# Flamingo-style gated attention with a sparse expert stage: the attention's engine orders are rewritten

## The chip, the cores and the metric

One core of a Trainium2 chip runs the whole program. The metric is the device time of that core in microseconds (us), from the first to the last instruction of an execution with what lies around it; lower is better. The engines are TensorE (PE: matmuls; PEld is its weight load), VectorE (DVE), ScalarE (ACT), GpSimd (POOL) and SyncE (SP, which only issues DMAs here). They run their own instruction lists and meet at semaphores.

## What is computed

`x` is 8 x 112 tokens of 512, `ctx` 8 x 375 rows of 128. With H = 16 heads:

```python
h = layernorm(x)
q = rope((h @ Wq.T per head) @ w_kc_q)            # 8*112 x 384 per head
kv_r = rope(ctx)                                  # 8 x 375 x 128
scores = (q @ W_qr) @ (kv_r @ W_kr).T             # per head
ctx_c = softmax(scores) @ kv_r
x = x + tanh(g_xattn) * concat_h(ctx_c @ w_kc_kv.T) @ Wo.T
x = x + tanh(g_ffn) * sum_e gate_e * (silu(silu(y @ w1) @ w2) @ w3)   # y = layernorm(x), top 4 of 8 experts
```

All in float32 accuracy: a matrix that enters a large product is split into a rounded part ("hi", made by ScalarE) and the rest ("lo", made by VectorE, for weights by GpSimd), and the product is three matmuls (`three_pass`, lines 34 to 36).

## The kernel before, in words

`build_attention` runs first, `build_experts` after it. The attention has one list of instructions per engine, written out by hand: each engine's block is a Python loop over the heads that calls small helpers, each helper waits on its semaphores and issues one or a few instructions. What stands behind a waiting instruction on its engine waits too.

**Start.** SyncE loads `x` in four pieces, then the query tables `cos_q`, `sin_q`, head 0's small weights (`load_gm`), head 1's large ones (`load_qc`), the context tables and the context `kvr` in two halves (lines 213 to 222). VectorE makes statistics and normalizes even tiles, ScalarE odd ones; TensorE transposes them (`turn_row`); `x_high`, `x_low` split them.

**A head h** (group j = h // 4, place k = h % 4). TensorE: `q_head(h, c)` makes 128 query columns in `bank_q[c]` for the half c of the tokens (four parts of three matmuls); `latents(h, c)` makes 3 blocks of 128 rotated later; `g_product(h)` multiplies `wqr` and `wkr` into G in `bank_m`; `m_product(h)` multiplies `wkv` and `wo` into M, also in `bank_m`; `score_query(h, c)` multiplies the rotated queries by G into `u` (4 heads are kept). The query rotation: ScalarE copies halves (`swap`) into `turned`, GpSimd multiplies by the sine (`sine`, line 244), VectorE multiplies by the cosine (`cosine_part`, 505) and adds (`add_sine`, the rope sums, 513). GpSimd also makes the low parts of the weights two heads ahead (`low_part`, 235 and 237).

**The context** (8 chunks, one per batch entry) is rotated once, in group 0: chunks 0 and 1 by VectorE (its `rotate_context`, 466 to 477), chunks 2 to 7 by GpSimd (246 to 257, two per head), VectorE adds the halves (`add_context`, 482). TensorE transposes each chunk (`turn_context`, 650) into the banks of `kv_bank`; `kv_high` and `kv_low` (486) split them.

**After every fourth head** (k = 3) a loop over 8 batch entries b and 4 heads hh runs: `scores` (three matmuls), `row_max` (522), `exp` (352), `invert_sum` (526), GpSimd's product with the reciprocal (278), `turn` (transpose, 713), `pT_high`, `pT_low` (530), `attend` into `bank_m`, `context_high`, `context_low` (536), and `project` with M, for 7 token tiles ("chunks"), summed into `acc` by VectorE (`accumulate`, 541). The four scores of batch entry 0 are made before the loop, from `u`. Between them lie a few pieces of the next head. The seventh chunk's sum is left to the next head 4j (lines 575 and 576):

```python
for i in range(QC):
    cosine_part(h, 1, i)
    add_sine(h, 0, i)
if j and k == 0:
    accumulate(j - 1, NT - 1)
for i in range(QC):
    add_sine(h, 1, i)
```

and TensorE's `q_head(h + 1, 0)`, which overwrites that bank, waits for it (`acc_ready`, line 770).

**Experts.** After a barrier: second layernorm, routing, then a loop over experts, in which TensorE runs at full load.

## Time and profile before

| what | value |
|---|---|
| median of 3 runs | 1387.68 us (1387.06 to 1388.19) |
| the profiled execution's own time | 1383.28 us |
| its span | 1381.2 us |
| PE busy | 1278.1 us, 93% |
| DVE, ACT, POOL busy | 715.2, 655.0, 379.6 us |
| mean granted TensorE clock | 0.959 of full speed |

Two lines of the page show the span in 40 slices of 34.5 us: the busy share of TensorE in tenths, and the clock that it was granted, in tenths of full speed.

```profile
PE   5878989898989899966999999999999999999996
PEclk9898999999999999957999999999999999999998
```

The attention fills the first 17 slices, the experts the rest; between them lies the second layernorm with the routing. A timeline row reads: start, duration, engine, line, operation, output <- inputs, shape, count, and in brackets the idle time before it with what ended it. A matmul's duration includes its way through the array; the distance of two starts is what it costs. `_hi`, `_lo` are the two parts of a matrix.

### The profile page before, as it was taken

Reading aid. Unit: us, or ns where it says so; the run is one execution under the profiler, and the core shown is the slowest. Engines: PE = TensorE matmul, PEld = TensorE weight load, DVE = VectorE, ACT = ScalarE, POOL = GpSimd, SP = SyncE. Lnnn points to the kernel's source line nnn. Section 1 sums busy time; section 2 is a strip of 40 time slices with the busy share of each in tenths; the row PEclk is TensorE's granted clock in tenths of the full one; section 3 lists DMA queues with packets and bytes.
Section 4 is the critical chain, followed back from the end, with each engine's and each line's share of the span. In section 5 each row is a group of like instructions: output and inputs, shape, how many; then the busy total and the mean of one; then the engine's idle time right before and its main releaser. Section 6 shows DMA issues by size and latency. Waiting matters only on the chain.

```text
span 1381.2 us, 17823 instructions
## 1 busy us (share of the span) xinstructions
PE 1278.1 (93%) x5985; PEld 1064.1 (77%) x5986; DVE 715.2 (52%) x1265; ACT 655.0 (47%) x1245; POOL 379.6 (27%) x354
## 2 busy tenths in 40 slices
PE   5878989898989899966999999999999999999996
PEld 4667867787678667854878889989899888898885
DVE  4886748765876576555442344434434344343432
ACT  4566546645664566432343344444444444444432
POOL 2783347434642554231101100111001110111011
PEclk9898999999999999957999999999999999999998
DMA  5100001000100000063343343453534434444232
GB/s 187 54 27 28 1 27 54 28 1 28 54 28 0 28 14 1 0 241 107 114 138 70 121 137 76 136 122 121 153 76 134 119 97 133 95 137 129 84 121 46
DMA packets 44553, 112.74 MB, mean 82 GB/s; under 512 B 5988, under 2 KB 13022, under 8 KB 44504
## 3 DMA queue, kind: packets, MB, share of 16 engines
q1 hardware_dynamic: 36296, 93.76, 20.9%
q0 software_dynamic: 7488, 17.83, 6.7%
q8 instruction: 27, 0.44, 0.1%
q10 hardware_dynamic: 720, 0.53, 0.1%
q14 instruction: 22, 0.18, 0.0%
HBM read 97.94 MB, written 14.16 MB: 81 GB/s over the span
## 4 chain that ended last, share of the span: by engine, by line
PE 54%; DVE 1%; DMA 1%; issue 0%; POOL 0%; SPq 0%; ACT 0%; ACTq 0%; POOLq 0%; DVEq 0%
PE bank_h L34 13%; PE bank_h L36 12%; PE bank_h L35 12%; PE bank_y L34 4%; PE bank_y L35 4%; PE bank_y L36 4%; PE bank_t L1340 1%; PE bank_t L1350 1%; PE bank_t L1311 1%; PE bank_h L1318 0%; DMA iota<-in_iota 0%; DMA xg<-xn_rows,idx_next 0%; PE bank_t L1357 0%; SPq L1031 0%; PE bank_y L1350 0%
## 5 line engine op out<-in xcount | busy, mean ns | idle before, releaser
L1284 DVE TENSOR_TENSOR h_lo<-h_full,h_hi 128x512 fp32r<-128x512 f32 x128 | 88.6, 692 | 366.6 <-ACT h_hi L1132 366.6
L1131 ACT ACTIVATE h_full<-bank_h 128x512 f32<-128x512 f32 x128 | 76.6, 599 | 304.0 <-PE bank_h L36 304.0
L34 PE MATMUL bank_h<-h_hi,w_hi 128*128 128x512 f32 (+1 forms) x512 | 198.0, 387 | 0.0
L36 PE MATMUL bank_h<-h_hi,w_lo 128*128 128x512 f32 (+1 forms) x512 | 195.0, 381 | 0.0
L35 PE MATMUL bank_h<-h_lo,w_hi 128*128 128x512 f32 (+1 forms) x512 | 194.5, 380 | 0.0
L1212 DVE TENSOR_TENSOR w_lo<-raw,w_hi 128x1024 fp32r<-128x1024 f32 x128 | 155.3, 1224 | 30.6 <-ACT w_hi L1106 30.6
L1081 POOL DMA_INDIRECT out_x<-y_sb,idx x32 | 50.5, 1579 | 343.4 <-ACT y_sb L1144 343.4
L1106 ACT ACTIVATE w_hi<-raw 128x1024 fp32r<-128x1024 f32 x132 | 138.4, 1063 | 13.0 <-DMA raw<-in_units 13.0
L244 POOL TENSOR_TENSOR turned<-turned,sin_q 128x448 f32<-128x448 f32 x96 | 121.8, 1293 | 77.5 <-ACT turned L331 77.5
L278 POOL TENSOR_TENSOR probs<-probs,rinv 112x375 f32<-112x375 f32 x128 | 103.7, 813 | 140.6 <-DVE rinv L526 140.6
L1072 POOL DMA_INDIRECT xg<-xn_rows,idx_next x36 | 38.2, 1060 | 325.6 <-DVE idx_next L1236 317.4
L352 ACT ACTIVATE probs<-bank_b,nmax 112x375 f32<-112x375 f32 x128 | 73.5, 575 | 85.9 <-DVE nmax L522 85.9
L36 PEld LDWEIGHTS bank_h<-h_hi,w_lo 128*128 128x128 f32 x512 | 96.1, 188 | 16.9
L35 PEld LDWEIGHTS bank_h<-h_lo,w_hi 128*128 128x128 f32 x512 | 96.2, 188 | 15.3
L34 PEld LDWEIGHTS bank_h<-h_hi,w_hi 128*128 128x128 f32 x512 | 96.2, 188 | 15.0
L34 PE MATMUL bank_y<-w_hi,h_hi 128*128 128x512 f32 x256 | 103.4, 404 | 3.0 <-DVE w_lo L1212 3.0
L34 PE MATMUL bank_h<-xT_hi,w_hi 128*128 128x512 f32 (+1 forms) x256 | 101.9, 398 | 2.4 <-issue 2.4
L35 PE MATMUL bank_y<-w_lo,h_hi 128*128 128x512 f32 x256 | 101.5, 396 | 0.0
L36 PE MATMUL bank_y<-w_hi,h_lo 128*128 128x512 f32 x256 | 101.4, 396 | 0.0
L35 PE MATMUL bank_h<-xT_lo,w_hi 128*128 128x512 f32 (+1 forms) x256 | 98.0, 383 | 0.0
L36 PE MATMUL bank_h<-xT_hi,w_lo 128*128 128x512 f32 (+1 forms) x256 | 97.9, 382 | 0.0
L513 DVE TENSOR_TENSOR roped<-roped,turned 128x448 f32<-128x448 f32 x96 | 88.7, 960 | 0.0
(230 smaller groups left out, 2647.4 us busy)
## 6 DMA issues: line engine op xcount, KB each, us to landing
raw<-in_units SPq DMA_DIRECT2D x132, 512.0 KB, 3.5
wo<-in_wo SPq DMA_DIRECT2D x16, 256.0 KB, 2.8
wq_raw<-in_wq SPq DMA_DIRECT2D x15, 256.0 KB, 3.1
wc_raw<-in_wc SPq DMA_DIRECT2D x15, 192.0 KB, 3.3
out_x<-acc SPq DMA_DIRECT2D x1, 1792.0 KB, 12.1
xn_rows<-xn SPq DMA_DIRECT2D x1, 1792.0 KB, 12.7
acc<-in_x SPq DMA_DIRECT2D x3, 512.0 KB, 6.7
wqr<-in_wqr SPq DMA_DIRECT2D x16, 96.0 KB, 2.3
```

Of the source, the lines that this page charges most:

```text
L34: mm(out, lhs_hi, rhs_hi, start=first, stop=False)
L35: mm(out, lhs_hi, rhs_lo, start=False, stop=False)
L36: return mm(out, lhs_lo, rhs_hi, start=False, stop=last)
L244: pool.tensor_tensor(v, v, sin_q[:, i:i + 1, :].to_broadcast([P, B // 2, S]), ALU.mult).then_inc(sine_ready, 1)
L278: pool.tensor_tensor(probs[:, hh, :], probs[:, hh, :], rinv[:, hh:hh + 1].to_broadcast([S, L]), ALU.mult).then_inc(prob_ready, 1)
L352: nc.scalar.activation(probs[:, hh, :], score_bank(b, hh)[0:S, 0:L], ACT.Exp, bias=nmax[:, hh:hh + 1], accum_out=rowsum[:, hh:hh + 1]).the ...
L513: v.tensor_tensor(roped[:, c, i, :], roped[:, c, i, :], turned[:, c, i, :], ALU.add).then_inc(rope_ready, 1)
L1081: pool.indirect_dma_start(sum_rows, bass.IndirectOffsetOnAxis(ap=idx[:, i:i + 1], axis=0), y_sb[:, i, :], None, compute_op=ALU.add).then_i ...
L1106: nc.scalar.activation(w_hi[:, u % RING, :], raw[:, u % RAW, :], ACT.Copy).then_inc(unit_hi, 1)
L1131: nc.scalar.activation(h_full[:, m % 2, :], bank_h[m % 3][:, :], ACT.Silu)
L1212: v.tensor_tensor(w_lo[:, u % RING, :], raw[:, u % RAW, :], w_hi[:, u % RING, :].bitcast(F32), ALU.subtract).then_inc(unit_lo, 1)
L1284: v.tensor_tensor(h_lo[m // FK][:, m % FK, 0:CAP], h_full[:, m % 2, 0:CAP], h_hi[m // FK][:, m % FK, 0:CAP].bitcast(F32), ALU.subtract).th ...
```

## The change

Only `build_attention` changes, and nothing of what is computed.

1. *Start.* ScalarE makes a dummy square root right at its beginning and the two tanh only after the last normalization, so its list has two table loads in the attention instead of three (square root, tanh; the one before the first exponential is gone). It loads head 0's large weights before the gates. VectorE makes the low parts of tiles 0 to 3 before it scales and normalizes tiles 4 and 6; `q_high(0, 1)`, `q_low(0, 1)` move behind half of the copies and three cosine products; `g_product(0)` moves ahead of `latents(0, 1)`. SyncE loads the context tables and chunks 0 and 1 right behind `x`, and head 1's weights, the query tables and head 0's small weights behind these.
2. *Context.* GpSimd rotates all eight chunks, the first two before the low part of head 1's weights; VectorE only adds, two chunks a head. Four buffers instead of two. Chunks 4 and 5 are transposed in head 2, between the halves of the score query, chunks 6 and 7 in head 3, one before the first score and one behind the second. The banks change so that `bank_m` is not among them.
3. *Chunk sum.* `accumulate(j - 1, NT - 1)` moves ahead of the cosine products of the second half.
4. *Last heads of a group.* `row_max` and `invert_sum` of batch entry 0 stand between the rope sums of the second half. `m_product` moves from inside the loop to before the third score; two of the four parts of `q_head(h + 1, 1)` to before the fourth score. `w_high` and GpSimd's `low_part` for two heads ahead move from this place into batch entries 3 and 4 of the loop.
5. *Last heads of all.* M of heads 14 and 15 is made in `bank_q[0]` and `bank_q[1]`, both in head 15, and waits for the last queries' low part instead of G's copy.

```diff
-        kv_bank = [bank_b[1], bank_b[2], bank_b[1], bank_b[2], bank_q[1], bank_m, bank_q[1], bank_m]
+        kv_bank = [bank_b[1], bank_b[2], bank_b[1], bank_b[2], bank_b[1], bank_b[2], bank_q[1], bank_q[1]]
+        def m_bank(h):
+            return bank_q[h - (H - 2)] if h >= H - 2 else bank_m
...
@@ GpSimd
             low_part(0)
+            pool.wait_ge(table_loaded, 32)
+            for b in range(KV_EARLY):
+                rotate_context(b)
             low_part(1)
...
+                for b in range(B):
+                    for hh in range(HQ):
+                        pool.wait_ge(inv_ready, HQ * (B * j + b) + hh + 1)
+                        pool.tensor_tensor(probs[:, hh, 0:L], probs[:, hh, 0:L], rinv[:, hh:hh + 1].to_broadcast([S, L]), ALU.mult).then_inc(prob_ready, 1)
+                    if b == 4 and h + 2 < H:
+                        low_part(h + 2)
@@ ScalarE, in the loop over batch entries
+                    if b == 3 and h + 2 < H:
+                        w_high(h + 2)
@@ VectorE
                 for i in range(QC):
                     cosine_part(h, 0, i)
+                if h == 0:
+                    q_low(0, 1)
+                if j and k == 0:
+                    accumulate(j - 1, NT - 1)
                 for i in range(QC):
                     cosine_part(h, 1, i)
                     add_sine(h, 0, i)
-                if j and k == 0:
-                    accumulate(j - 1, NT - 1)
...
-                        rotate_context(0)
-                        rotate_context(1)
+                    if j == 0:
+                        add_context(2 * k)
+                        add_context(2 * k + 1)
...
-                for hh in range(3):
-                    row_max(j, 0, hh)
+                row_max(j, 0, 0)
+                add_sine(h, 1, 0)
+                row_max(j, 0, 1)
+                add_sine(h, 1, 1)
+                invert_sum(j, 0, 0)
+                row_max(j, 0, 2)
+                add_sine(h, 1, 2)
+                invert_sum(j, 0, 1)
+                invert_sum(j, 0, 2)
+                if h + 1 < H:
+                    q_low(h + 1, 0)
+                    m_low(h)
                 u_low(h, 0)
                 u_low(h, 1)
@@ TensorE
                     score_query(h, 0)
+                    if h == 2:
+                        pe.wait_ge(kvT_ready, 4)
+                        turn_context(4)
+                        turn_context(5)
                     score_query(h, 1)
...
+                if h + 1 == H:
+                    m_product(h - 1)
+                    m_product(h)
                 if j == 0:
-                    turn_context(4)
-                    pe.wait_ge(g_ready, h + 1)
-                    turn_context(5)
+                    turn_context(6)
                 scores(j, 0, 0)
                 scores(j, 0, 1)
+                if h + 1 < H:
+                    m_product(h)
                 scores(j, 0, 2)
                 score_query(h, 0)
                 score_query(h, 1)
+                if h + 1 < H:
+                    q_head(h + 1, 1, range(0, 2))
                 scores(j, 0, 3)
```

VectorE, from the end of group 0 into head 4, before (`acc` is the chunk sum, `roped<-bank` a cosine product, `roped<-roped` a rope sum):

```order
L505 TENSOR_TENSOR roped<-bank_b,cos_q 128x448 x3
L505 TENSOR_TENSOR roped<-bank_g,cos_q 128x448
L513 TENSOR_TENSOR roped<-roped,turned 128x448
...
L505 TENSOR_TENSOR roped<-bank_b,cos_q 128x448
L513 TENSOR_TENSOR roped<-roped,turned 128x448
L541 TENSOR_TENSOR acc<-bank_q,acc 128x512
L513 TENSOR_TENSOR roped<-roped,turned 128x448 x3
```

and changed:

```order
L512 TENSOR_TENSOR roped<-bank_b,cos_q 128x448 x3
L548 TENSOR_TENSOR acc<-bank_q,acc 128x512
L512 TENSOR_TENSOR roped<-bank_g,cos_q 128x448
L520 TENSOR_TENSOR roped<-roped,turned 128x448
...
L512 TENSOR_TENSOR roped<-bank_b,cos_q 128x448
L520 TENSOR_TENSOR roped<-roped,turned 128x448 x4
```

The sum moved ahead of three cosine products and three rope sums.

VectorE, head 7, from the last rope sums into the first batch entry, before (`nmax` is a row maximum, `rinv` a reciprocal, `qhk_lo`, `m_lo`, `u_lo` low parts of queries, M and score query):

```order
L513 TENSOR_TENSOR roped<-roped,turned 128x448 x4
L501 TENSOR_TENSOR qhk_lo<-bank_q,qhk_hi 128x448
L522 TENSOR_REDUCE nmax<-bank_b 112x1 x3
L526 RECIPROCAL rinv<-rowsum 112x1 x3
L518 TENSOR_TENSOR u_lo<-bank_g,u_hi 128x448 x2
...
L530 TENSOR_TENSOR pT_lo<-bank_g,pT_hi 125x3x112
L526 RECIPROCAL rinv<-rowsum 112x1
L496 SCALAR_TENSOR_TENSOR m_lo<-bank_m,tanh_gate,m_hi 128x512
```

and changed:

```order
L529 TENSOR_REDUCE nmax<-bank_b 112x1
L520 TENSOR_TENSOR roped<-roped,turned 128x448
...
L533 RECIPROCAL rinv<-rowsum 112x1
L529 TENSOR_REDUCE nmax<-bank_b 112x1
L520 TENSOR_TENSOR roped<-roped,turned 128x448
L533 RECIPROCAL rinv<-rowsum 112x1 x2
L508 TENSOR_TENSOR qhk_lo<-bank_q,qhk_hi 128x448
L503 SCALAR_TENSOR_TENSOR m_lo<-bank_m,tanh_gate,m_hi 128x512
L525 TENSOR_TENSOR u_lo<-bank_g,u_hi 128x448 x2
```

The maxima stand between the sums, and M's low part left the loop.

TensorE, end of head 2 and head 3 up to the fourth score, in the change (`ident,kvr` is a transposed chunk, `roped,g_mat` the score query, `wo,wkv` M, `kvT,u` a score):

```order
L664 MATMUL bank_b<-ident,kvr 128x125 x6
L715 MATMUL bank_g<-roped,g_mat 128x448 x3
L664 MATMUL bank_b<-ident,kvr 128x125 x6
L715 MATMUL bank_g<-roped,g_mat 128x448 x3
...
L664 MATMUL bank_q<-ident,kvr 128x125 x3
L34 MATMUL bank_b<-kvT_hi,u_hi 112x376
...
L664 MATMUL bank_q<-ident,kvr 128x125 x3
L688 MATMUL bank_m<-wo,wkv 128x512
```

Before, chunks 4 to 7 all stood in head 3, 4 and 5 before the first score, 6 and 7 behind the third.

## Rows read from the trace of the kernel before

**Rows 1.** Waits of TensorE in the attention: engine, line, releaser: us in total, times, longest.
```profile
PE bank_q L34 <- DVE acc L541: 13.3, 3, 4.5
```

**Rows 2.** Timeline of the start, ScalarE and VectorE: start us, us, instruction, [idle before, releaser].
```profile
9.66 1.28 ACT L298 ACT_TABLE_LOAD   x1 [0.90 <-DVE mean_var L447]
10.95 0.30 ACT L298 ACTIVATE rstd<-mean_var,eps_col 128x4 f32<-128x4 f32 x1
...
16.52 0.17 DVE L451 RECIPROCAL rstd<-rstd 128x3 f32<-128x3 f32 x1
...
17.72 0.68 DVE L463 TENSOR_TENSOR xnT_lo<-bank_g,xnT_hi 128x512 fp32r<-128x512 f32 x1
```

**Rows 3.** Timeline of TensorE and GpSimd, second half of head 0.
```profile
29.95 0.47 PE L34 MATMUL bank_g<-qhk_hi,wc_hi 128*128 128x448 f32 x1 [1.29 <-DVE qhk_lo L501]
...
29.84 1.29 POOL L235 TENSOR_TENSOR wq_lo<-wq_raw,wq_hi 128x512 fp32r<-128x512 f32 x1 [13.73 <-ACT wq_hi L293]
...
32.04 7.83 POOL L244 TENSOR_TENSOR turned<-turned,sin_q 128x448 f32<-128x448 f32 x6
```

**Rows 4.** Timeline of VectorE, GpSimd and TensorE, heads 0 and 1.
```profile
44.79 0.83 DVE L472 TENSOR_TENSOR kv_rot<-kvr,sin_k 125x192 f32<-125x192 f32 x1
...
51.08 1.37 DVE L477 TENSOR_TENSOR kvr<-kvr,kv_rot 125x384 f32<-125x384 f32 x1
...
45.37 0.70 POOL L254 TENSOR_TENSOR kv_rot<-kvr,sin_k 125x192 f32<-125x192 f32 x1
...
50.59 3.95 POOL L244 TENSOR_TENSOR turned<-turned,sin_q 128x448 f32<-128x448 f32 x3
...
53.13 0.71 PE L34 MATMUL bank_g<-qhk_hi,wc_hi 128*128 128x448 f32 x1 [3.90 <-DVE u_lo L518]
...
57.36 0.47 PE L34 MATMUL bank_q<-xnT_hi,wq_hi 128*128 128x448 f32 x1
```

**Rows 5.** Timeline of TensorE, first matmuls of heads 2 and 3, and head 3's context transposes.
```profile
68.04 0.71 PE L34 MATMUL bank_b<-qhk_hi,wc_hi 128*128 128x448 f32 x1
...
85.39 0.44 PE L34 MATMUL bank_b<-qhk_hi,wc_hi 128*128 128x448 f32 x1 [1.21 <-DVE kvT_lo L486]
...
101.71 0.89 PE L650 MATMUL bank_q<-ident,kvr 125*128 125x125 f32 x3 [6.04 <-DVE kvT_lo L486]
```

**Rows 6.** Timeline of TensorE, first three heads of group 1.
```profile
188.60 0.71 PE L34 MATMUL bank_q<-xnT_hi,wq_hi 128*128 128x448 f32 x1 [4.45 <-DVE acc L541]
...
195.42 1.02 PE L669 MATMUL bank_m<-wo,wkv 128*128 128x512 f32 x2
...
205.39 0.47 PE L34 MATMUL bank_q<-xnT_hi,wq_hi 128*128 128x448 f32 x1
...
210.40 1.02 PE L669 MATMUL bank_m<-wo,wkv 128*128 128x512 f32 x2
211.26 4.67 PE L696 MATMUL bank_g<-roped,g_mat 128*128 128x448 f32 x12
```

**Rows 7.** Timeline of VectorE and TensorE, last head of group 1 and its first batch.
```profile
239.80 4.50 DVE L513 TENSOR_TENSOR roped<-roped,turned 128x448 f32<-128x448 f32 x4
...
251.67 0.16 DVE L526 RECIPROCAL rinv<-rowsum 112x1 f32<-112x1 f32 x1 [0.32 <-ACT probs L352]
...
252.91 0.54 DVE L522 TENSOR_REDUCE nmax<-bank_b 112x1 f32<-112x375 f32 x1
...
254.26 0.53 DVE L522 TENSOR_REDUCE nmax<-bank_b 112x1 f32<-112x375 f32 x1
...
248.24 0.42 PE L34 MATMUL bank_b<-kvT_hi,u_hi 128*112 128x376 f32 x1 [2.65 <-DVE u_lo L518]
```

**Rows 8.** Timeline of TensorE and VectorE, head 15 and its first batch.
```profile
511.22 2.08 PE L669 MATMUL bank_m<-wo,wkv 128*128 128x512 f32 x2 [3.38 <-ACT g_mat L337]
...
522.25 0.54 DVE L522 TENSOR_REDUCE nmax<-bank_b 112x1 f32<-112x375 f32 x1
...
526.03 0.55 PE L713 MATMUL bank_g<-ident,probs 112*125 112x112 f32 x3 [0.28 <-POOL probs L278]
```

258 lines of the change are left out of this document (123 added, 135 removed).

## The prediction

> **What bounds the kernel now.** I read the waits of TensorE first, then the timelines of TensorE, VectorE, ScalarE and GpSimd around each wait. TensorE is busy 93% of the span, so only what makes it wait, or lowers its clock, is worth anything. All edits lie in the attention. There the largest total is 13.3 us in three waits of 4.5 us, all for the sum of the last output chunk [rows 1]. The rest is spread: the start [rows 2, 3], a wait for the low parts in the second head [rows 4], the context chunks in the third and fourth [rows 5], the passage from projections to softmax in each last head of a group [rows 7], and a wait for the copy of G in head 15 [rows 8]. In the third head after each group TensorE never waits: from one M product to the next it takes 210.40 - 195.42 = 15.0 us, of which the eight query parts take 210.40 to 205.39 = 5.0 us for 24 matmuls, 0.21 us each, and the M product 211.26 - 210.40 = 0.86 us [rows 6]. After a wait of 4.45 us the same 24 matmuls take 195.42 - 188.60 = 6.8 us [rows 6]: the lower of the two clock levels, 1.2 GHz, costs 1.8 us there. The expert stage has no edit; I move it rigidly.
>
> **Term 1, start to the first softmax loop: -12.6 us.** I step TensorE forward from wait to wait.
> Start: the table load of 1.28 us for the square root lay between the variances and the deviation [rows 2]; it is now done while x is loaded: -1.3. VectorE no longer does the reciprocal, shift and two normalizations, 17.72 - 16.52 = 1.2 us, ahead of the fourth low part that TensorE waits for [rows 2]. Statistics and variances of the last three tiles stay ahead of it, and ScalarE's fourth high part now follows the second deviation, for which I take back 0.5. Sum -2.0.
> The row shows the activation at the end of the load with no further pause [rows 2]. The Trainium skill (ScalarE: Activation LUTs, What ACT_TABLE_LOAD costs) adds a drain of 1.38 us to each load; by it the start would gain 3.4 instead of 2.0. The measured load decides.
> Second half of head 0: its rotated queries are started at 29.95 after a wait of 1.29 [rows 3]. Its high part now stands behind six half copies on ScalarE, its low part behind three cosine products: +0.5, so 28.4. The G product goes into that wait.
> From there to the query parts of head 2: nine matmuls 1.9, eight query parts 5.0, then M, score query, latents and G as in 195.42 to 205.39, 10.0 [rows 6], together 45.3; I add 0.7 of lower clock, 46.0. Now it is 57.36 [rows 4]: -11.4. This holds because VectorE's own rotation of two chunks, 44.79 to 52.45 = 7.7 us, which stood ahead of the low parts that TensorE waited 3.90 us for [rows 4], is gone; two sums remain, and the low parts are done by 43.
> GpSimd takes both rotations. Its two there take 45.37 to 50.59 = 5.2 us [rows 4], and they now lie before about 21 us, where it was idle until the weights at 29.84 [rows 3]. If that cover were gone, they would delay the sines and so the rope sums by up to 5.2.
> Heads 1 to 3 have fewer hidden places. The chain GpSimd sines (7.83 us for six [rows 3]), rope sums, low parts, context sums, context low parts runs at its own pace, and TensorE now catches up with it. I place the first context low parts at 58.0, 1.4 after TensorE wants head 2's latents: -10.0 against 68.04 [rows 5]. The next two are ready 85.39 - 10.0 = 75.4 [rows 5], but chunks 4 and 5 are now turned between the halves of the score query, which TensorE reaches at 72.1: a **new wait of 3.3**, and 0.9 for the clock. Head 3 starts at 79.0: -6.4. At chunk 6 I expect a new wait of 2.7, because VectorE adds it only behind the cosine products; in exchange the wait of 6.04 at 101.71 [rows 5] with its 1.8 of clock goes: -5.1 net. M's low part leaves the loop's chain (term 3): -1.1. Together -12.6. The bounds are -8 (both new waits half as long again, and 2 us more at the lower clock) and -20 (no new wait).
>
> **Term 2, the chunk sum: -18.6 us.** The sum (0.68 us) waits for a projection that ends before the second half's matmuls begin, yet it stood behind three cosine products and three rope sums. Put ahead, it ends while TensorE is still in the G product. The wait 4.45 and the 1.8 of clock go [rows 6]: 6.2, three times [rows 1]. The head then is like the next one, whose other engines keep up; what is late next is nothing. Bounds per group: 4.5 (clock not regained) and 6.3.
>
> **Term 3, last heads of groups 1 and 2: -6.8 us.** Four rope sums take 4.50 us beside GpSimd's weight subtraction [rows 7], over 1.1 each; the subtraction (1.29 us for its larger part, undisturbed [rows 3]) now comes in the fifth batch. Three row maxima sit between these sums instead of behind them. I walk VectorE: the last sum ends at 244.2, the first low part at 246.2, and TensorE starts the fourth score there instead of at 248.24: -2.0 [rows 7]. The two query parts (6 matmuls, 1.2 us) and the M product (0.86) fill what is left of the gaps. In the loop, M's low part between 251.67 and 252.91 [rows 7] delays the chain of maximum, exponential and reciprocal by 1.2; that goes too. The chain's pace, 254.26 - 252.91 = 1.35 us a head [rows 7], keeps the gain of 3.2, with 0.2 from the shorter second batch: 3.4 each. The displaced weights (ScalarE and GpSimd in batches 3 and 4) are hidden, since TensorE needs about 2.1 us a round there, with projections, against the chain's 1.35. With that cover gone they cost 1.3 + 1.0 (three quarters of the columns) = 2.3 for each of three groups. Bounds of the term: -3 and -9.
>
> **Term 4, last head: -3.4 us.** The M products of heads 14 and 15 no longer wait 3.38 us for G's copy, nor does low clock follow [rows 8]. But the rope sums bound it soon: I find the fourth row maximum at 518.9, now 522.25 [rows 8]. From there the chain paces TensorE (wait of 0.28 in a round [rows 8]). Bounds -1 and -6.
>
> **Sum** -12.6 - 18.6 - 6.8 - 3.4 = -41.4 us. Against the profiled execution, 1383.28 us, this gives 1341.9; the median of the runs shown lies 4.4 above that execution, so the predicted median is 1387.68 - 41.4 = **1346.3 us**. A measurement of this kernel can tell about 0.2%, 2.8 us, from no change.
>
> **Rivals.**
> 1. *No new waits in heads 2 and 3.* Sums beside an idle GpSimd are faster than I took them. 3.3 + 0.9 + 2.7 + 1.4 = 8.3 more: 1338.0. For it: those sums have taken from 1.1 us [rows 7] down to less elsewhere. Against: GpSimd's sines follow each other without a pause [rows 3].
> 2. *The displaced weights and the interleaving fall short.* Batches 3 and 4 pay 2.3 three times, and terms 3 and 4 give half: 6.9 + 5.1 = 12.0 less, 1358.3. For it: more waits in a fixed order.
> 3. *GpSimd is late with the early rotations.* If they took twice VectorE's 7.7 us, 15.4, they would end near 30 instead of 21, the second head's weights and all six sines of head 0 would come 5.8 later: 1352.1. Against: beside each other GpSimd needed 5.2 us for what took VectorE 7.7 [rows 4]. The Trainium skill (GPSIMD Engine Reference, 3.1 Elementwise) has GpSimd at about half VectorE's speed for this operation and keeps elementwise work on VectorE; by that rule this is the outcome.
> 4. *The chunk sum is not early.* If the projection's result came only with the second half's latents, the sum would gain 1.5 a group, not 6.2: 1360.4. Against: the wait's row names the sum, and its place on VectorE explains the time.
> 5. *Slower: the clock.* With M and two query parts out of the loop, TensorE pauses in every round of the first batches. If it were then granted 1.2 GHz through three batches of each group, 12 x 4 x 1.35 = 65 us, 90% busy, would take up to twice as long: +58 - 41.4, 1404.3. It decides from 41 us of matmuls at the lower level. Against: the last group's rounds already wait 0.28 [rows 8] and run at full clock.
>
> **Chances.** Forecast 0.60 (its own range 1340 to 1353), rival 1: 0.12, rival 2: 0.13, rival 3: 0.08, rival 4: 0.04, rival 5: 0.03. The range 1334 to 1364 takes in rivals 1 to 4 and most of the terms' bounds. Faster by over 0.2%: 0.96; within it: 0.01; slower: 0.03.
>
> **What would show it.** Right: no row of TensorE waiting for the sum of chunks; the fourth score 2 us earlier in groups 1 and 2; rounds of the first batch at 1.35 us with a short wait in each; two table loads in attention, not three; head 0's low parts no longer waited for; new waits at the turned chunks 4 and 6. Wrong: a granted clock under that of now in the loops; a GpSimd wait ahead of the second head's weights; rows of TensorE waiting for probabilities in batch 5. If the time misses, term 1 is the likeliest, since it alone rests on new waits that no row of now shows.

## The result, and the profile after

The changed kernel takes **1346.87 us** (median of 4 runs, 1345.88 to 1348.41) beside 1387.37 us of the kernel before: ratio 0.971, interval 0.969 to 0.973, 40.5 us faster. A second series of five, on another occasion, gave 1347.95 beside 1386.86: 38.9 us. The forecast was 1346.3, so the total came out; the terms did so less well, as the parts below show. Not all scatter is the attention's: from its first matmul to the end, the expert stage, in which no kernel here has an edit, takes 785.3 to 785.5 us in four of the fourteen profiles (before and changed are two of them) and 787.7 to 788.5 in the other ten.

The profiled execution took 1346.54 us (span 1344.7). Against the profiled execution of before that is only 36.7 us, because that one lay some 4 us under its median, as the prediction had noted. The page of the changed kernel, busy time and the clock that TensorE was granted, in 40 slices:

```profile
PE 1267.8 (94%) x5985; PEld 1055.4 (78%) x5986; DVE 705.0 (52%) x1259; ACT 653.6 (49%) x1245; POOL 384.0 (29%) x360
...
PEclk9899999999999999759999999999999999999998
```

TensorE has lost no work (5985 matmuls in both kernels); it is busy 10.3 us less, 1267.8 instead of 1278.1, since fewer of them run at the lower clock, and the rest of the gain is waits. The clock's slices in the attention (the first 17) are nearly all 9. Its waits, from the view of waits of the changed kernel (engine, line, releaser: us in total, times, longest):

```profile
PE bank_g L732 <- POOL probs L283: 4.1, 13, 0.9
...
PE bank_q L664 <- DVE kvr L489: 3.2, 1, 3.2
PE bank_b L34 <- DVE kvT_lo L493: 3.1, 1, 3.1
```

The 13.3 us for the sum of the last chunk [rows 1] have no row any more. In their place stand 13 short waits for probabilities, and two new long ones at the start of head 2 and in head 3, besides one of 1.9 at the turn of chunk 4.

The start, from the timelines of the changed kernel (start us, us, instruction, idle before it and releaser), answers to [rows 2, 3]:

```profile
3.80 1.28 ACT L382 ACT_TABLE_LOAD   x1 [3.80 <-issue]
...
9.80 0.30 ACT L312 ACTIVATE rstd<-mean_var,eps_col 128x4 f32<-128x4 f32 x1 [4.50 <-DVE mean_var L467]
...
16.91 0.71 PE L34 MATMUL bank_q<-xnT_hi,wq_hi 128*128 128x448 f32 x1 [2.16 <-DVE xnT_lo L483]
...
19.62 0.60 POOL L257 TENSOR_TENSOR kv_rot<-kvr,sin_k 125x192 f32<-125x192 f32 x1 [4.45 <-DMA kvr<-in_ctx]
...
29.91 0.48 PE L34 MATMUL bank_g<-qhk_hi,wc_hi 128*128 128x448 f32 x1 [1.11 <-DVE qhk_lo L508]
```

The table load lies in ScalarE's idle time before the variances and the deviation comes 1.15 us earlier. The attention has two table loads, at 3.80 and 17.91, where it had three (3.21, 9.66 and 95.65). GpSimd rotates chunks 0 and 1 from 19.62 on, as soon as the context has arrived, and ends at 24.05; before the second head's weights it then waits 0.86 us for ScalarE. The forecast named a wait of GpSimd there as a sign against itself, but this one shows the opposite: GpSimd is early. The second half's latents start at 29.91, not at 28.4 as I had it (28.34 in a second profile of the same kernel: the start moves by 1.4 us from profile to profile). Heads 1 to 3, TensorE and VectorE, answer to [rows 4, 5]:

```profile
46.80 0.47 PE L34 MATMUL bank_q<-xnT_hi,wq_hi 128*128 128x448 f32 x1
...
61.12 0.71 PE L34 MATMUL bank_b<-qhk_hi,wc_hi 128*128 128x448 f32 x1 [3.13 <-DVE kvT_lo L493]
61.63 0.57 PE L35 MATMUL bank_b<-qhk_lo,wc_hi 128*128 128x448 f32 x1
...
92.84 0.54 PE L664 MATMUL bank_q<-ident,kvr 125*128 125x125 f32 x3 [3.17 <-DVE kvr L489]
...
51.12 5.47 DVE L520 TENSOR_TENSOR roped<-roped,turned 128x448 f32<-128x448 f32 x4
56.52 1.14 DVE L508 TENSOR_TENSOR qhk_lo<-bank_q,qhk_hi 128x448 fp32r<-128x448 f32 x2
57.58 0.74 DVE L503 SCALAR_TENSOR_TENSOR m_lo<-bank_m,tanh_gate,m_hi 128x512 fp32r<-128x512 f32 x1
58.24 1.71 DVE L489 TENSOR_TENSOR kvr<-kvr,kv_rot 125x384 f32<-125x384 f32 x2
59.87 0.99 DVE L493 TENSOR_TENSOR kvT_lo<-bank_b,kvT_hi 128x375 fp32r<-128x375 f32 x2
```

Up to 46.80 the forecast (46.0) holds; the second profile of the kernel has 45.17. From 47.46 VectorE is busy without a pause to 60.9, and TensorE waits for the two context low parts that end this stretch. The last heads, groups 1 and 3, answer to [rows 7, 8]:

```profile
229.57 0.61 DVE L520 TENSOR_TENSOR roped<-roped,turned 128x448 f32<-128x448 f32 x1
...
234.65 0.33 PE L34 MATMUL bank_b<-kvT_hi,u_hi 128*112 128x376 f32 x1
...
239.15 0.55 PE L732 MATMUL bank_g<-ident,probs 112*125 112x112 f32 x3 [0.27 <-POOL probs L283]
240.49 0.55 PE L732 MATMUL bank_g<-ident,probs 112*125 112x112 f32 x3 [0.28 <-POOL probs L283]
...
485.74 0.54 DVE L529 TENSOR_REDUCE nmax<-bank_b 112x1 f32<-112x375 f32 x1
```

The fourth score of group 1 starts without a wait of its own, where it waited 2.65 us [rows 7]; counted from the head's G product it starts at 11.65 instead of 13.61, the 2.0 us of the forecast. The rounds behind it are 1.34 us apart with a short wait in each. In head 15 the fourth row maximum comes 12.7 us after the start of G (473.02); before it was 15.3 (506.91 to 522.25 [rows 8]).

For all that follows, one table: the time from the start of one head's G product to that of another (G8 is that of head 8), in each kernel's timeline of TensorE, and the median with the median of the kernel before in the same series. The last stage ends at the first matmul of the experts. "Changed, again" is experiment 10; the rows below it are experiments 1 to 9, 11 and 12, in this order. The sums are mine.

| kernel | G0-G1 | G1-G3 | G3-G4 | G4-G8 | G8-G12 | G12-G15 | G15-experts | median / before |
|---|---|---|---|---|---|---|---|---|
| before | 23.07 | 32.69 | 94.03 | 135.15 | 136.46 | 52.08 | 88.98 | |
| changed | 18.07 | 40.15 | 91.84 | 125.44 | 125.44 | 44.21 | 86.26 | 1346.87 / 1387.37 |
| changed, again | 17.79 | 40.74 | 91.00 | 125.53 | 125.43 | 44.22 | 86.65 | 1347.95 / 1386.86 |
| chunk_late | 17.98 | 40.30 | 91.87 | 131.43 | 132.22 | 51.35 | 86.51 | 1367.06 / 1385.81 |
| chunk_alone | 24.21 | 33.09 | 93.74 | 129.51 | 129.50 | 45.07 | 89.00 | 1366.73 / 1385.81 |
| kv_first | 17.87 | 40.42 | 91.22 | 125.43 | 125.44 | 44.21 | 86.43 | 1347.71 / 1385.81 |
| sum_early | 17.71 | 37.99 | 86.29 | 125.45 | 125.45 | 44.21 | 86.74 | 1342.03 / 1385.81 |
| rot_back | 23.81 | 40.39 | 92.61 | 125.46 | 125.49 | 44.22 | 86.26 | 1355.10 / 1386.23 |
| rows_back | 17.90 | 41.80 | 90.95 | 126.50 | 126.53 | 44.21 | 87.59 | 1351.93 / 1386.23 |
| m_back | 18.00 | 40.24 | 91.79 | 126.63 | 126.60 | 44.22 | 86.75 | 1350.36 / 1386.23 |
| weights_back | 17.77 | 40.80 | 92.82 | 126.20 | 126.26 | 44.21 | 86.24 | 1349.41 / 1386.23 |
| last_m_back | 17.76 | 40.72 | 90.99 | 125.53 | 125.43 | 45.07 | 88.21 | 1350.46 / 1386.86 |
| better | 17.39 | 38.25 | 85.42 | 125.50 | 125.52 | 44.22 | 86.35 | 1339.47 / 1386.86 |
| better2 | 17.36 | 36.54 | 84.00 | 125.46 | 125.45 | 44.21 | 86.20 | 1335.98 / 1385.44 |

Where two kernels share a stage, the groups agree within 0.1 us, G15 to the experts within 0.5, and head 1 to head 4 together within 1.1. So a step of 1 us in a group is read from the table, though no median would show it. G of head 0 stands elsewhere in the kernel before (behind the second latents), so the first column and the start before it compare only among kernels of one kind.

### The profile page after: what moved, and what is told of

The parts are those of the page before. It is cut to its first block, busy times and chain, and to the rows that moved or that the text cites. A ratio compares the mean times of both kernels' runs of the same rounds, so it can differ in the third digit from the quotient of the medians.

```text
span 1344.7 us, 17812 instructions
## 1 busy us (share of the span) xinstructions
PE 1267.8 (94%) x5985; PEld 1055.4 (78%) x5986; DVE 705.0 (52%) x1259; ACT 653.6 (49%) x1245; POOL 384.0 (29%) x360
## 4 chain that ended last, share of the span: by engine, by line
PE 56%; DVE 1%; DMA 1%; issue 0%; POOL 0%; SPq 0%; ACT 0%; ACTq 0%; DVEq 0%; POOLq 0%
PE bank_h L34 13%; PE bank_h L36 13%; PE bank_h L35 13%; PE bank_y L34 4%; PE bank_y L35 4%; PE bank_y L36 4%; PE bank_t L1365 1%; PE bank_t L1375 1%; PE bank_t L1336 1%; PE bank_h L1343 0%; DMA iota<-in_iota 0%; DMA xg<-xn_rows,idx_next 0%; PE bank_t L1382 0%; POOL xg L1097 0%; SPq L1056 0%
## 5 line engine op out<-in xcount | busy, mean ns | idle before, releaser
L1097 POOL DMA_INDIRECT xg<-xn_rows,idx_next x36 | 38.2, 1060 | 325.6 <-DVE idx_next L1261 317.4
L520 DVE TENSOR_TENSOR roped<-roped,turned 128x448 f32<-128x448 f32 x96 | 84.2, 906 | 0.0
## 6 DMA issues: line engine op xcount, KB each, us to landing
xn_rows<-xn SPq DMA_DIRECT2D x1, 1792.0 KB, 12.7
```

The source lines that it names most:

```text
L520: v.tensor_tensor(roped[:, c, i, :], roped[:, c, i, :], turned[:, c, i, :], ALU.add).then_inc(rope_ready, 1)
```

## The experiments

**1. The chunk sum put back.** In the changed kernel:

```diff
-                if j and k == 0:
-                    accumulate(j - 1, NT - 1)
                 for i in range(QC):
                     cosine_part(h, 1, i)
                     add_sine(h, 0, i)
+                if j and k == 0:
+                    accumulate(j - 1, NT - 1)
```

> The changed kernel with one edit taken back: the sum of the last chunk (accumulate of the group before) stands again behind all cosine products and the first three rope sums, in the first head of groups 1 to 3. Theory (term 2): each of the three waits of 4.45 us is back, with 1.8 us of lower clock behind it: 3 x 6.2 = 18.6 us more than the changed kernel, 1346.9 + 18.6 = 1365.5 us. Rival (the projection's result comes late anyway): 3 x 1.5 = 4.5 us more, 1351.4. A second rival, that the other edits left less to wait for there: 3 x 4.45 = 13.4 us more without the clock, 1360.3.

Measured 1367.06 us (1364.87 to 1367.85), ratio to before 0.987 (0.985 to 0.989). The three groups' stages grow by 5.99, 6.78 and 7.14 us, 19.9 together, and no other stage of the table by more than 0.3 against the first profile of the changed kernel. From the timeline of TensorE of this kernel, group 1:

```profile
176.22 0.93 PE L679 MATMUL bank_m<-wkr,wqr 64*128 64x128 f32 x6
181.59 0.71 PE L34 MATMUL bank_q<-xnT_hi,wq_hi 128*128 128x448 f32 x1 [4.44 <-DVE acc L548]
...
188.09 1.02 PE L688 MATMUL bank_m<-wo,wkv 128*128 128x512 f32 x2
```

The wait is back, and the 24 matmuls behind it take 6.5 us instead of 5.0. The theory holds. What I had too small is the lower clock in groups 2 and 3, 2.3 and 2.7 us (6.78 and 7.14 less 4.44) instead of 1.8. Both rivals fall.

**2. The chunk sum alone.** The same edit, forward, in the kernel before.

> The kernel before with only this edit: the sum of the last chunk ahead of the second half's cosine products. Theory: 18.6 us less than before, 1387.4 - 18.6 = 1368.8 us, and no row of TensorE that waits for that sum; the gain does not depend on the other edits. Rival: something else in that head is late next (a new wait of some 2 us per group), 1387.4 - 12.6 = 1374.8. Rival 4 of the prediction: 1382.9.

Measured 1366.73 us (1362.52 to 1367.83), ratio 0.986 (0.984 to 0.988): 19.1 us less. Against before, the stages shrink by 5.64, 6.96 and 7.01. Timeline of TensorE, group 1:

```profile
184.91 0.93 PE L663 MATMUL bank_m<-wkr,wqr 64*128 64x128 f32 x6
...
190.76 1.02 PE L669 MATMUL bank_m<-wo,wkv 128*128 128x512 f32 x2
...
199.88 0.93 PE L663 MATMUL bank_m<-wkr,wqr 64*128 64x128 f32 x6
```

5.85 us from G to M, as in the head of the kernel before that never waited, where G stands at 204.53 and M at 210.40 [rows 6]. One moved line is half of what the change gains, nothing is late next, and the gain neither needs nor helps the other edits.

**3. Context low parts first.** VectorE, heads 1 and 2 of the changed kernel:

```diff
+                    if h == 1:
+                        kv_low(0)
+                        kv_low(1)
+                        u_low(1, 0)
+                        m_low(1)
+                        u_low(1, 1)
+                        for b in range(2, 6):
+                            add_context(b)
+                        continue
...
                     if h < H - 2:
                         m_low(h)
-                    if j == 0:
-                        add_context(2 * k)
-                        add_context(2 * k + 1)
```

> The changed kernel with another order on VectorE in heads 1 and 2: the context low parts that TensorE waits for come directly behind the query low parts, M's low part and the context sums of chunks 2 to 5 behind them, at the end of head 1. Theory: in the changed kernel TensorE waits 3.13 us at 61.12 and 1.89 us at 79.41 for low parts whose high parts were done 5 and 2 us earlier, so VectorE's own order is the cause; two sums and M's low part, 1.71 + 0.66 = 2.4 us, leave the first wait, 1.8 us leave the second, and the lower clock from 61.1 to 66.9 (2.6 us) goes: 4.2 to 6.8 us less, 1340.1 to 1342.7 us. Rival: the rope sums at 1.37 us each are the bound, and the low parts come no more than 0.7 us earlier: within 1 us of 1346.9. Rival: the sums at the end of head 1 push the cosine products of head 2 late, by up to 2 us.

Measured 1347.71 us (1345.88 to 1349.10), ratio 0.973 (0.971 to 0.975): nothing gained. Timelines of TensorE and VectorE of this kernel:

```profile
58.39 0.44 PE L34 MATMUL bank_b<-qhk_hi,wc_hi 128*128 128x448 f32 x1 [0.91 <-DVE kvT_lo L493]
65.69 0.47 PE L34 MATMUL bank_b<-qhk_hi,wc_hi 128*128 128x448 f32 x1 [4.03 <-DVE roped L512]
...
59.77 5.33 DVE L489 TENSOR_TENSOR kvr<-kvr,kv_rot 125x384 f32<-125x384 f32 x4
65.02 1.67 DVE L512 TENSOR_TENSOR roped<-bank_b,cos_q 128x448 f32<-128x448 f32 x3
```

The first half of the theory is shown: the wait of 3.13 is 0.91, so VectorE's own order made it. But four context sums at 1.33 us each, put at the end of head 1, hold the cosine products of head 2 until 65.0, and the sixth latent waits 4.03 us for them. The last rival came true, at twice its size: the wait was moved, not removed.

**4. The sums of chunks 6 and 7 in the gaps.** VectorE, head 3:

```diff
                 for i in range(QC):
+                    if h == 3 and i < 2:
+                        add_context(6 + i)
                     cosine_part(h, 0, i)
...
                 if j == 0:
-                    add_context(6)
-                    add_context(7)
+                    kv_low(6)
...
                 row_max(j, 0, 0)
                 add_sine(h, 1, 0)
-                if j == 0:
-                    kv_low(6)
```

> The changed kernel with the context sums of chunks 6 and 7 in the gaps between the cosine products of head 3 instead of behind all of them, and the low part of chunk 6 ahead of the first row maximum. Theory: the wait of 3.17 us for the sum of chunk 6 at 92.84 is VectorE's order alone, and goes, with some of the wait of 1.11 at 95.52 and of the lower clock up to 104 behind it: 3 to 6 us less, 1341 to 1344 us. Rival: the wait moves to the low part of chunk 6 or to the third score, which need the cosine products of the second half: 0 to 1.5 us less.

Measured 1342.03 us (1340.78 to 1344.56), ratio 0.970 (0.968 to 0.972). Head 3 shrinks by 4.7 to 5.5 us against the two profiles of the changed kernel. The waits of 3.17 and 1.11 are one:

```profile
89.47 0.54 PE L663 MATMUL bank_q<-ident,kvr 125*128 125x125 f32 x3 [2.07 <-DVE kvT_lo L493]
```

and the clock stays up. Granted clock in two stretches (window, us, busy us and matmuls, clock, DMA share, GB/s), of the changed kernel

```profile
62.00:68.00 6.00, 6.00 (x19) 0.57 0.01 3
92.00:98.00 6.00, 4.05 (x15) 0.71 0.00 0
```

and of this one:

```profile
62.00:68.00 6.00, 6.00 (x32) 1.00 0.01 3
92.00:98.00 6.00, 6.00 (x25) 1.00 0.50 156
```

The theory holds for head 3. The first of the two stretches has no edit in it: TensorE waited 3.13 us before it in the one and 3.23 in the other, and was then granted 1.2 GHz for most of it in the one, not at all in the other. That is 2.2 to 2.8 us of G1 to G3 that this edit did not earn.

**5. The rotations of chunks 0 and 1 back on VectorE**, the rest of the change kept:

```diff
-                    if j == 0:
+                    if h == 0:
+                        dve.wait_ge(table_loaded, 32)
+                        dve.wait_ge(kv_loaded[0], 16)
+                        rotate_context(0)
+                        rotate_context(1)
+                    elif j == 0:
                         add_context(2 * k)
                         add_context(2 * k + 1)
```

> The changed kernel with the rotation of context chunks 0 and 1 back on VectorE, between M's low part and the first low parts of head 0, as before; GpSimd starts with chunk 2. Theory: VectorE is busy there for 7.7 us instead of the 1.73 us of the two sums, so the low parts of head 0's score query come some 6 us later, TensorE waits about 4 us for them in head 1, and the rope sums of head 1 and all that hangs on them come later too: 4 to 7 us more than the changed kernel, 1351 to 1354 us, with G of head 1 at 50 instead of 45.9 us. Rival: the chain of heads 1 to 3 is set by GpSimd's sines, and GpSimd without the two rotations gives it back: 0 to 2 us more. Rival 3 of the prediction (GpSimd late with the rotations): 2 to 5 us less than the changed kernel.

Measured 1355.10 us (1352.55 to 1358.16), ratio 0.978 (0.976 to 0.980). G0 to G1 grows by 5.7 to 6.0 us and the next three heads by 1.0 to 1.3. Timelines of VectorE and TensorE of this kernel:

```profile
45.50 1.37 DVE L493 TENSOR_TENSOR kvr<-kvr,kv_rot 125x384 f32<-125x384 f32 x1
...
47.55 0.71 PE L34 MATMUL bank_g<-qhk_hi,wc_hi 128*128 128x448 f32 x1 [3.96 <-DVE u_lo L534]
```

The wait of before [rows 4] is back at 3.96 us with the lower clock behind it. Rival 3 of the prediction is shown wrong: GpSimd does these rotations from 19.62 to 24.05, before its next work is ready.

**6. Row maxima behind the rope sums again**, groups 1 to 3:

```diff
-                if k < HQ - 1:
+                if k < HQ - 1 or j:
                     for i in range(QC):
                         add_sine(h, 1, i)
...
                 row_max(j, 0, 0)
-                add_sine(h, 1, 0)
+                if j == 0:
+                    add_sine(h, 1, 0)
```

(the other two in the same way).

> The changed kernel with the three row maxima of the last heads of groups 1 to 3 behind all rope sums again, on VectorE alone; M's product and the two query parts stay where the change puts them. Theory (terms 3 and 4): the first exponentials start later and the fourth score 2.0 us later per group: 6 us more, 1353 us. Rival: the third score, which needs the last cosine product, and the score query, which needs all rope sums, set the pace whatever the maxima do: within 1 us of 1346.9. Rival: VectorE's rope sums were held up by the maxima, and the score query comes earlier: 1 to 2 us less.

Measured 1351.93 us (1350.65 to 1352.81), ratio 0.975 (0.974 to 0.976). The table has +1.06, +1.09 and about +1.1 (0.8 to 1.3) at the end: some 3.2 us, half of what I expected. The medians differ by more, 5.1; the profile of this kernel has 2.7 us of its difference in the expert stage, where there is no edit. Timeline of TensorE:

```profile
235.70 0.43 PE L34 MATMUL bank_b<-kvT_hi,u_hi 128*112 128x376 f32 x1 [0.80 <-DVE u_lo L525]
```

The fourth score waits again, 0.80 us, not 2.65 as before, since the two query parts and M still stand ahead of it. Counted from G it starts at 12.61 instead of 11.65: the row maxima are worth 1.0 of the 2.0 us.

**7. M of heads 7 and 11 back in the loop:**

```diff
-                if h + 1 < H:
+                if j == 0:
                     m_product(h)
...
                             scores(j, b + 1, hh)
+                        if 0 < j < NQ - 1 and b == 0 and hh == 0:
+                            m_product(h)
```

(its high and low part likewise).

> The changed kernel with M of heads 7 and 11 (product, high part, low part) back behind the first turn of the softmax loop. Theory (term 3): M's low part delays the chain of maximum, exponential and reciprocal by 1.2 us in each of the two groups, while TensorE's M product of 0.86 us fills waits of 0.28 us there: 2.4 us more, 1349.3 us. Rival: TensorE is the bound in batches 1 and up, and the slack of the first batch swallows the low part: within 0.5 us.

Measured 1350.36 us (1349.41 to 1352.18), ratio 0.974 (0.973 to 0.976). The table: +1.19 and +1.16, 2.35 where 2.4 was expected. VectorE's timeline of this kernel, first batch of group 1:

```profile
237.72 0.75 DVE L505 SCALAR_TENSOR_TENSOR m_lo<-bank_m,tanh_gate,m_hi 128x512 fp32r<-128x512 f32 x1 [0.42 <-ACT m_hi L354]
238.39 0.54 DVE L531 TENSOR_REDUCE nmax<-bank_b 112x1 f32<-112x375 f32 x1
```

The low part's wait and work, 0.42 and 0.67 us, stand ahead of the row maximum.

**8. The weights split at their old place**, groups 0 to 2 (`w_high` ahead of the exponentials on ScalarE, `low_part` behind the sines on GpSimd):

```diff
                 sine(h)
+                if h + 2 < H:
+                    low_part(h + 2)
...
-                    if b == 4 and h + 2 < H:
-                        low_part(h + 2)
...
-                    if b == 3 and h + 2 < H:
-                        w_high(h + 2)
```

> The changed kernel with the weights of the head after next split (high part on ScalarE, low part on GpSimd) between the query high part and the first exponential again, instead of in batches 3 to 5, in the last heads of groups 0 to 2. Theory (term 3): GpSimd's subtraction stands beside the rope sums, which take 1.1 instead of 0.6 us each, and 1.03 us of ScalarE stands ahead of the exponentials: 1 us more per group, 3 us, 1350 us. Rival 2 of the prediction: the displaced weights cost 2.3 us per group in batches 3 and 4, which now goes: 7 us less, 1340. Rival: all of it is hidden on either side: within 1 us.

Measured 1349.41 us (1347.68 to 1350.70), ratio 0.973 (0.972 to 0.975). The table: +0.76 and +0.82 in groups 1 and 2, and from G3 to G4, head 3 with the first passage, 1.0 to 1.8. In head 7 two of the rope sums take 1.23 and 0.95 us instead of 0.61 each, beside GpSimd's subtractions, and the fourth score starts at 12.32 after G instead of 11.65. So the theory's mechanism is shown. Rival 2's first half, that the displaced weights cost 2.3 us a group, is shown wrong: they earn 0.8 in groups 1 and 2.

**9. M of the last two heads back in G's bank:**

```diff
         def m_bank(h):
-            return bank_q[h - (H - 2)] if h >= H - 2 else bank_m
+            return bank_m
```

(with the products, high and low parts at their old places).

> The changed kernel with the M products of heads 14 and 15 back in the bank of G, the first behind head 14's query parts, the second behind the copy of G of head 15. Theory (term 4): TensorE waits about 3.4 us again for the copy of G in head 15, and the scores and the score query start later; but the rope sums bound that stretch, so it costs less than the wait: 2 to 3.4 us more than the changed kernel, 1349 to 1350.3 us. Rival: the rope sums bound it whatever M does, 0 to 1 us more.

Measured 1350.46 us (1345.73 to 1351.48), ratio 0.973 (0.971 to 0.976), 2.5 us over the changed kernel in the same series; the table has 0.85 + 1.56 = 2.4. Timeline of TensorE:

```profile
476.70 1.14 PE L679 MATMUL bank_m<-wo,wkv 128*128 128x512 f32 x2 [3.38 <-ACT g_mat L350]
```

A wait of 3.38 us taken away was worth 1.6, besides the product of 0.86 that moved out of head 14: the theory's "less than the wait" holds.

**10. The changed kernel again.**

> The changed kernel unchanged, beside the next one on the same chip: 1346.9 us within 2 us. It shows which steps of the stages repeat: the start up to the first G product should differ by up to 2 us (it hangs on loads), the groups by under 0.3 us, and the lower clock in heads 2 and 3, if it is the waits' doing, comes back in the same places; if it is chance, it comes and goes by some 2.5 us.

Measured 1347.95 us (1346.06 to 1349.92). Its waits in heads 1 to 3 are the same within 0.4 us. The lower clock comes back behind the same two waits, but not for the same time: 0.81 instead of 0.57 from 62 to 68 us, 0.50 instead of 0.71 from 92 to 98. G1 to G3 and G3 to G4 differ by +0.6 and -0.8 with nothing changed.

**11. A better order.** Five steps: the second query half's high and low part one place earlier in head 0; low parts first, with the sums of chunks 2 and 3 in the cosine gaps of head 2 and those of 4 and 5 between query low parts; experiment 4, with M's product ahead of the turn of chunk 7; M's low parts in the second batch of head 15. The core of it:

```diff
                     cosine_part(h, 0, i)
+                    if h == 2 and i < 2:
+                        add_context(2 + i)
...
                     q_low(h + 1, 0)
+                    if h == 2:
+                        add_context(4)
...
+                if h + 1 < H:
+                    m_product(h)
                 if j == 0:
                     pe.wait_ge(kvT_ready, 7)
                     turn_context(7)
```

> The changed kernel with five steps moved, each in a stage of its own. Head 0: the high and low part of the second query half one half copy and one cosine product earlier, 0.8 us less up to G of head 1. Heads 1 and 2: the context low parts first, but this time the sums of chunks 2 and 3 in the gaps between the cosine products of head 2, and those of 4 and 5 beside the query low parts: the waits of 3.13 and 1.89 us shrink to 0.9 and 0.3 and no new one comes, 3 to 6 us less. Head 3: the sums of chunks 6 and 7 in the cosine gaps as measured before, and M's product ahead of the turn of chunk 7, which waits: 5.5 to 6.5 us less. Head 15: M's low parts behind the first row maxima, in the second batch, where TensorE is the bound: 1.3 us less. Together 10 to 14 us less than the changed kernel run beside it, 1333 to 1337 us. Rival: GpSimd's sines and VectorE's sums slow each other down when they share the cosine gaps (a sum of 0.53 us takes 0.9 to 1.37 beside GpSimd), so that heads 1 and 2 give nothing: 7 us less, 1340 us.

Measured 1339.47 us (1338.13 to 1342.45), ratio to before 0.967 (0.965 to 0.969); 8.5 us under the changed kernel beside it. By stage against that one: -0.4, -2.5, -5.6 and, in head 15, -0.3. Timelines of TensorE and VectorE, head 2:

```profile
73.65 0.86 PE L671 MATMUL bank_b<-ident,kvr 125*128 125x125 f32 x6 [3.31 <-DVE kvT_lo L493]
...
65.33 4.66 DVE L520 TENSOR_TENSOR roped<-roped,turned 128x448 f32<-128x448 f32 x4
```

The wait at head 2's start is 0.92 as in experiment 3, but a wait of 3.31 us stands where 1.89 stood. Against the changed kernel beside it, TensorE reaches the G product of head 2 4.4 us earlier (60.54 instead of 64.98), but the four rope sums end only 1.2 us earlier (69.99 instead of 71.23), since beside GpSimd's sines they take 4.66 us together instead of 2.65. The total came out between the theory (1333 to 1337) and the rival (1340), which was about right on heads 1 and 2. In head 15 M's low parts only moved: the fourth row maximum is 1.0 us earlier, and the second batch pays most of it back.

**12. The same with two more steps:** both halves of head 2's score query ahead of the turns of chunks 4 and 5, and a wait for each context low part only at the latent that reuses its bank.

```diff
                     score_query(h, 0)
+                    score_query(h, 1)
                     if h == 2:
                         pe.wait_ge(kvT_ready, 4)
                         turn_context(4)
                         turn_context(5)
-                    score_query(h, 1)
...
+                    if h in (2, 3) and c == 0 and i:
+                        pe.wait_ge(kvT_ready, i + (4 if h == 3 else 0))
```

> The five steps of the run before this one, and two more: in head 2 both halves of the score query stand ahead of the turns of chunks 4 and 5, so that 2.05 us of matmuls lie in the wait of 3.31 us for the low parts of chunks 2 and 3; and in heads 2 and 3 only the second and third latents wait for the context low part in their own bank, not the first as well. Theory: the wait for low parts in head 2 shrinks from 3.31 to about 1 us, the low clock behind it (4.12 us for six matmuls that take 2.42 at the higher level) goes, and head 3 starts 1 us late at most because its banks are free later: 1.5 to 4 us less than the run before, 1335.5 to 1338 us. Rival: the low parts of chunks 4 and 5 come later by as much, because their turns do, and head 3 waits for them instead: within 1 us of 1339.5.

Measured 1335.98 us (1335.29 to 1336.89), ratio to before 0.964 (0.962 to 0.966). Timeline of TensorE, heads 2 and 3:

```profile
73.64 0.86 PE L671 MATMUL bank_b<-ident,kvr 125*128 125x125 f32 x6 [1.80 <-DVE kvT_lo L493]
...
75.81 0.74 PE L34 MATMUL bank_b<-qhk_hi,wc_hi 128*128 128x448 f32 x1 [0.70 <-DVE kvT_lo L493]
```

The time lies in the theory's range, but the theory holds in part only: 3.31 became 1.80 + 0.70, not about 1, and the lower clock did not go, it stands for some eight matmuls behind the wait of 0.70. G1 to G3 gives 1.7 us, and G3 to G4 gives 1.4, where the wait of 1.22 us for the low part of chunk 6 in head 3 is gone. This version is the fastest: 49.5 us under before where the change has 40.5 and 38.9, so some 9 to 11 us better than the change.

## Why the prediction was right, and where it was not

**The sum.** The profiled executions of the kernels whose start to G4 is that of the change put G4 at 176.05 to 178.02, on average 176.95 (six of them); the two with the old start have 183.22 and 184.91, on average 184.07. With the stages of the table, and "changed" and "changed, again" averaged:

| term | predicted | measured |
|---|---|---|
| 1: start to the first softmax | -12.6 | -7.1 |
| 2: chunk sum, three groups | -18.6 | -20.3 (put back -19.9, alone -19.6) |
| 3: last heads, groups 1 and 2 | -6.8 | -7.4 |
| 4: last head | -3.4 | -3.4 |
| sum | -41.4 | -38.2 |

Term 2 is what the first heads of the groups lost between G products, 6.34, 6.97 and 7.01 us. Term 3 is what groups 1 and 2 lost, 9.67 and 11.03 us, less the first two of these; term 4 is G15 to the experts, -2.5, and the product that left head 14, -0.86. The medians give 38.9 and 40.5, so the sum of the traces is right to some 2 us. That 1346.3 came within 0.6 us of the measurement is in part luck: term 1 was 5.5 us too large and the others together 2.3 us too small, and the median that I started from, 1387.68, lies above what the kernel before has in its later series (1385.4 to 1386.9).

**The start was right**: TensorE's first three-pass matmul moved from 18.55 to 16.91, -1.6 where I had -2.0. The first load's activation stands at 5.09, right at its end (3.80 + 1.28), so the measured load was the right price. The drain of 1.38 us that the Trainium skill (ScalarE: Activation LUTs, What ACT_TABLE_LOAD costs) adds to it would have made the gain 3.4; no row here shows it.

**Term 1 failed in heads 2 and 3.** The steps up to the query parts of head 2 were right: 46.0 forecast, 46.80 found, 10.6 us earlier than before. Experiment 5 shows that the rotations' move brings 5.7 to 6.0 of it; for the rest (the start, the G product in the wait, less of the lower clock) no run was made. The step that failed is "I place the first context low parts at 58.0, 1.4 after TensorE wants head 2's latents". They came at 60.9, and TensorE started at 61.12, 6.9 us earlier than before and not 10.0. I had moved the old chain as a block by what TensorE gains. VectorE in the kernel before, to set beside 51.12, 5.47 and 58.24, 1.71 of the changed kernel:

```profile
59.39 2.64 DVE L513 TENSOR_TENSOR roped<-roped,turned 128x448 f32<-128x448 f32 x4
...
65.33 1.50 DVE L482 TENSOR_TENSOR kvr<-kvr,kv_rot 125x384 f32<-125x384 f32 x2
```

M's low part and two context sums stand ahead of the context low parts in both kernels. What differs is the rope sums. They start 8.3 us earlier, not 10, as three of the cosine products ahead of them wait 0.50 us each for ScalarE's half copies. And four of them take 5.47 us instead of 2.64: GpSimd's sines and weight subtractions, 45.34 to 56.1 without a pause, now run beside them, where before GpSimd had finished its sines at 59.94 and stood idle to 63.71. Against that, two waits for ScalarE in the chain, 0.59 and 0.88 us, are gone: 8.3 - 2.8 - 0.2 + 1.5 = 6.8 us. Experiment 3 shows what the order could have saved: with M's low part and the two sums behind the context low parts the wait of 3.13 is 0.91. The wait at the turn of chunk 4 came as forecast, at 1.89 instead of 3.3, so the two together are 5.0 us where I had 4.7; but the lower clock behind the first cost 2.5 us, where I had 0.9. Head 3 starts at 82.02 instead of 79.0.

The second step that failed is head 3: I gave it -6.2 (-5.1, and -1.1 for M's low part), and it brought -2.2 to -3.0. The wait of 6.04 [rows 5] was exchanged for 3.17 and then 0.7 to 1.1, where I had 2.7 and nothing, and the 1.8 of clock that I booked as a gain stayed: the clock was 0.71 from 92 to 98. The bound of -8, "both new waits half as long again, and 2 us more at the lower clock", describes nearly what happened, and even that was 0.9 too good.

**Term 2 was right in mechanism and 1.0 to 1.7 too small**: the clock costs 1.5 to 1.9 us in group 1 but 2.3 to 2.7 in groups 2 and 3 (stage less wait, in experiment 1 and in the kernel before). I had read one group and multiplied by three.

**Term 3 was right, and so were its parts.** I had 2.0 a group for the earlier fourth score, from the row maxima and GpSimd's moved subtraction together, 1.2 for M, 0.2 for the shorter second batch, and no cost for the weights in their new place. The fourth score came 2.0 earlier, 1.0 by the maxima and 0.7 by the weights. Put back one by one, the three cost 1.1, 0.8 and, for M, 1.2 us a group: 3.1 of the 3.7 that a group gained on average. For the rest no run was made. Where I was wrong is experiment 6, for which I took the whole 2.0 for the maxima alone.

**Term 4 was right.** The wait of 3.38 was worth 1.6, and with the M product 2.4; about 1 more comes from the row maxima.

**The rivals.** Rival 1 (no new waits) is excluded by the waits of 3.13, 1.89 and 3.17 us. Rival 2 fell with experiment 8 and with terms 3 and 4, which came whole. Rival 3 fell with experiment 5; GpSimd's rotations end at 24.05, later than the 21 that I had, since the context arrives only at 19.6, but ahead of its next work. Rival 4 fell with 1 and 2. Rival 5: the granted clock is 1.00 in the loops of groups 1 and 2, with waits of 0.21 to 0.28 us in the first four rounds of each.

What stays open is why the lower clock lasts longer behind a wait of 3.1 to 3.3 us in one execution than in the next, and in one did not come. No run was made for it.

## What to carry to other kernels

Read each engine's list at the place where the bounding engine waits: an instruction that nobody needs soon and that stands ahead of one that is needed at once is a cheap gain; one such call was half of 40 us here. When a chain is moved earlier, walk it anew instruction by instruction, because its pieces do not all move by the same time, and other neighbours run beside them (four rope sums took 5.47 us instead of 2.64); and put displaced work into gaps between instructions that wait anyhow, not behind them in a block (experiments 3 and 4: context sums in a block behind the low parts, no gain; in gaps, about 5 us in head 3). A wait that can't be shortened can be filled: 2.05 us of matmuls that were ready stood behind it, and with them ahead the wait of 3.31 us was 1.80 (experiment 12).

## What the hardware did that I had not expected

**VectorE beside GpSimd.** A rope sum, both of whose inputs lie in SBUF, takes 0.61 us alone, 1.0 to 1.1 between cosine products, and 1.16 to 1.37 on average for four in a row beside GpSimd's sines and subtractions, up to 1.69 for a single one; the context sums go from 0.55 to 1.33 on average for four in a row. The cosine products, with one input in PSUM, take 0.61 to 0.62 beside the same sines. GpSimd pays too, as its timeline in the changed kernel has it for three sines with no rope sum beside them and for three with:

```profile
27.15 3.33 POOL L248 TENSOR_TENSOR turned<-turned,sin_q 128x448 f32<-128x448 f32 x3
...
48.66 4.50 POOL L248 TENSOR_TENSOR turned<-turned,sin_q 128x448 f32<-128x448 f32 x3
```

The Trainium skill (SBUF — State Buffer, section "SBUF: two separate sides") has VectorE, for instructions with two inputs in SBUF, and GpSimd share a port pair that one of them holds for a whole instruction while the other waits. The rows above agree: by an estimate from them, a sum of 0.61 us plus the whole of a sine of 1.11 would last 1.7, and the longest lasts 1.69. So work moved to GpSimd was free here only where VectorE did not need two operands from SBUF at that time.

**The clock after a wait.** Eight profiles have the same instructions up to the start of head 2, where TensorE waits 3.13 to 3.29 us: those of the changed kernel (two) and of experiments 1, 4, 6, 7, 8 and 9. The mean granted clock from 62 to 68 us was 0.57, 0.81, 0.71, 1.00, 0.64, 0.63, 0.81 and 0.78 in them: the lower level followed in seven of eight, for different times. Their G1 to G2 takes 19.16 us (the one at 1.00) to 21.93. That is up to 2.8 us that come and go between executions with nothing changed, about the scatter of a kernel's runs; the expert stage's 2.2 to 3.2 us, from profile to profile, are as much again.
